# Residual rows fetched two blocks ahead, a norm taken one batch ahead, and one set of factors for three blocks

## The diff under test

Three places change. The norm of the projections (squares, root, scaling) for batch b+2 is done at the end of batch b, and for batch 1 ahead of batch 0; the loops over batches are written out. The sync engine issues the residual rows of block t+2 ahead of y of block t+2, and no longer those of t+1 behind it. The last layer norm's factors of blocks 4, 5 and 6 are computed in one set after the last gather, and those of block 7 after them.

```diff
 # projections, sync
+            if not last:
+                load_x(b + 2, B)
             store(K)
             store(KR)
-            if not last:
-                load_x(b + 2, B)
...
-        with sp.Fori(0, B - 2) as b:
+        for b in range(B - 2):
 # gpsimd
-                if j == 0 and not last:
-                    ahead.norm(pool, b + 1)
+                if j == 3 and b + 2 < B:
+                    ahead.norm(pool, b + 2)
...
+        ahead.norm(pool, 1)
         early(pool)
 # scalar
         transposed(0)
+        ahead.squares(act, 1)
...
-            if not last:
-                act.wait_ge(rms_step, b * 3 + 3)
-                ahead.squares(act, b + 1)
...
             if not last:
                 transposed(b + 1)
+            if b + 2 < B:
+                ahead.squares(act, b + 2)
             act.wait_ge(rot_ready, b * 2 + 2)
             high(b, QR, rot[:, 1, :])
 # vector
         dve.wait_ge(st_done, B * DMA)
+        ahead.normalise(dve, 1)
...
             middle(b, KR)
-            if not last:
-                ahead.normalise(dve, b + 1)
             split(b, Q, ring[NOPEQ % 3][:], dve_rel)
...
             middle(b, QR)
+            if b + 2 < B:
+                ahead.normalise(dve, b + 2)
 # vector, gpsimd, scalar, tensor: with Fori(0, B - 1) -> for b in range(B - 1)
 # output stage, sync
             for t in range(NBLK):
                 if t + 2 < NBLK:
+                    sp.wait_ge(x1_in[t % 2], (t // 2 + 1) * DMA)
+                    sp.dma_start(acc[:, (t + 2) * TT:(t + 3) * TT, :], rows(x1, t + 2)).then_inc(x1_in[t % 2], DMA)
                     load_y(t + 2)
-                if 1 <= t and t + 1 < NBLK:
-                    sp.wait_ge(x1_in[(t + 1) % 2], (t + 1) // 2 * DMA)
-                    sp.dma_start(acc[:, (t + 1) * TT:(t + 2) * TT, :], rows(x1, t + 1)).then_inc(x1_in[(t + 1) % 2], DMA)
                 if t + 2 < NE:
                     load_w(t + 2)
 # experts
+    LATE = EARLY // TT
+    FACTORS = [(t, t + 1) for t in range(LATE)] + [(LATE, NBLK - 1), (NBLK - 1, NBLK)]
...
             for t in range(NBLK):
                 gather(t)
-                if t >= 1:
+                if 1 <= t <= LATE:
                     rsqrt(t - 1)
-            rsqrt(NBLK - 1)
+            for n in range(LATE, len(FACTORS)):
+                rsqrt(n)
 # scalar
-                if k in finish_at:
+                if k in finish_at and finish_at[k] - 2 * TT < EARLY:
                     normalise(finish_at[k] - 2 * TT)
-            for i in range(max(finish_at.values()) + 1, NCOL + 2 * TT):
-                normalise(i - 2 * TT)
+            for s in range(EARLY, NCOL):
+                normalise(s)
```

More of the change, by code:

```diff
@@ L730, in batch @@
             for j in range(4):
-                if j == 0 and not last:
-                    ahead.norm(pool, b + 1)
+                if j == 3 and b + 2 < B:
+                    ahead.norm(pool, b + 2)
                 pool.wait_ge(m_ready, b * 4 + (j + 1))
                 pool.tensor_tensor(part[:, j, 2, :], r1[:, j, :], part[:, j, 1, :], ALU.subtract).then_inc(l_ready, 1)
+        ahead.norm(pool, 1)
         early(pool)
-        with pool.Fori(0, B - 1) as b:
+        for b in range(B - 1):
             batch(b, False)
@@ L773, in batch @@
                 transposed(b + 1)
+            if b + 2 < B:
+                ahead.squares(act, b + 2)
             act.wait_ge(rot_ready, b * 2 + 2)
             high(b, QR, rot[:, 1, :])
-        with act.Fori(0, B - 1) as b:
+        for b in range(B - 1):
             batch(b, False)
@@ L823, in batch @@
             middle(b, QR)
-        with dve.Fori(0, B - 1) as b:
+            if b + 2 < B:
+                ahead.normalise(dve, b + 2)
+        for b in range(B - 1):
             batch(b, False)
@@ L878, in batch @@
                 transposes(b + 1, False)
-        with pe.Fori(0, B - 1) as b:
+        for b in range(B - 1):
             batch(b, False)
@@ L1813, in col_of, with factors_of_col @@
         return n if n < EARLY else n - NTILE if n >= ENDS[-1] else None
+    LATE = EARLY // TT
+    FACTORS = [(t, t + 1) for t in range(LATE)] + [(LATE, NBLK - 1), (NBLK - 1, NBLK)]
+    MOST = TT * max(hi - lo for lo, hi in FACTORS)
+    def factors_of_col(s):
+        return next(n for n, (lo, hi) in enumerate(FACTORS) if s < hi * TT)
     def tile_of_col(s):
@@ L1826, in sem @@
             return ctx.enter_context(nc.semaphore("ex_" + name))
-        eps, mhalf = sb("eps", [P, TT]), sb("mhalf", [P, TT])
+        eps, mhalf = sb("eps", [P, MOST]), sb("mhalf", [P, MOST])
         rows = flat.rearrange("p (n d) -> p n d", d=D)
@@ L1838, in experts @@
         hT_hi, hT_lo = sb("hT_hi", [P, 2, DC, P], F32R), sb("hT_lo", [P, 2, DC, P], F32R)
-        zero = sb("zero", [P, TT])
+        zero = sb("zero", [P, MOST])
         psX, psH = ([ps(f"{n}{i}") for i in range(2)] for n in ("psX", "psH"))
@@ L1921, in gather, with rsqrt @@
                                                 bass.IndirectOffsetOnAxis(ap=idx[:, k, s:s + 1], axis=0)).then_inc(y_back[s % (GRING // TOPK)], DMA)
[L1923 to L1930, removed]
+            def rsqrt(n):
+                lo, hi = FACTORS[n]
+                pool.wait_ge(mv_ready, hi * TT)
+                cols, w = slice(lo * TT, hi * TT), (hi - lo) * TT
+                pool.tensor_tensor(ve[:, cols], mv[:, cols, 1], eps[:, 0:w], ALU.add).then_inc(rs_step, 1)
+                pool.wait_ge(rs_step, n + 1)
+                pool.tensor_tensor(rstd[:, cols], ve[:, cols], mhalf[:, 0:w], ALU.pow).then_inc(rs_step2, 1)
+                pool.tensor_tensor(nm[:, cols], zero[:, 0:w], mv[:, cols, 0], ALU.subtract).then_inc(rs_step2, 1)
+                pool.wait_ge(rs_step2, 2 * n + 2)
                 pool.tensor_tensor(nb[:, cols], nm[:, cols], rstd[:, cols], ALU.mult).then_inc(rs_ready, 1)
@@ L1943, in normalise @@
                     return
-                act.wait_ge(rs_ready, s // TT + 1)
+                act.wait_ge(rs_ready, factors_of_col(s) + 1)
                 nc.scalar.activation(acc[:, s, :], acc[:, s, :], ACT.Identity, bias=nb[:, s:s + 1],
```

## What the kernel has to compute

```python
x = layernorm(x + linear_attention(x))
xn = rmsnorm(x, w_ln1)                      # x / (sqrt(mean(x*x)) + eps) * w
kv, q = xn @ W_kvd, xn @ W_qd
k = cat(kv @ W_ku, rope(xn @ W_ropek)); qq = cat(q @ W_qu, rope(q @ W_ropeq)); v = kv @ W_vu
x2 = x + softmax(causal(qq k^T / 4)) @ v @ W_o
out = layernorm(x + x2 + moe(rmsnorm(x2, w_ln2)))
```

## Baseline

| what | value |
|---|---|
| time, median of 3 (lowest to highest) | 1645.71 us (1642.74 to 1647.85) |
| profiled execution: its own time, its span | 1645.33 us, 1643.6 us |
| TensorE busy, share of the span | 1477.7 us, 90% |
| VectorE busy | 1022.4 us, 62% |
| ScalarE busy | 755.2 us, 46% |
| GpSimd busy | 326.3 us, 20% |
| mean granted TensorE clock | 0.942 |

### One profiled run, no edit

One profiled execution on the slowest core, in us unless ns is written; L12 is line 12 of the kernel. 1 busy time (PEld: TensorE's weight loads), 2 busy tenths in 40 slices (PEclk: granted clock), 3 DMA queues, 4 the chain that ended last, 5 costly groups with the idle time before them and its releaser, 6 DMA issues. The chain is left out here.

```text
span 1643.6 us, 25970 instructions
## 1 busy us (share of the span) xinstructions
PE 1477.7 (90%) x8925; PEld 995.6 (61%) x8925; DVE 1022.4 (62%) x1829; ACT 755.2 (46%) x1772; POOL 326.3 (20%) x406
## 2 busy tenths in 40 slices
PE   6899999999998768699999999986988789999993
PEld 5677787886886544244444444432347667888882
DVE  6628428338334487877777677664426766568776
ACT  3512422323231234057777777764755333555543
POOL 3100100010010243200000000000017567206236
PEclk9999999999998989599999999997999789999996
DMA  4000100100002168714424324381235314435434
GB/s 144 26 26 1 51 26 0 51 0 26 27 25 62 51 229 270 232 47 92 99 70 99 94 69 106 88 272 51 72 110 190 131 62 156 143 105 182 126 104 128
DMA packets 101518, 157.95 MB, mean 96 GB/s; under 512 B 14324, under 2 KB 76148, under 8 KB 97828
## 3 DMA queue, kind: packets, MB, share of 16 engines
q1 hardware_dynamic: 95148, 139.75, 28.2%
q0 software_dynamic: 6144, 16.79, 3.2%
q10 hardware_dynamic: 120, 0.02, 0.0%
HBM read 89.97 MB, written 66.06 MB: 95 GB/s over the span
## 5 line engine op out<-in xcount | busy, mean ns | idle before, releaser
L1104 DVE TENSOR_REDUCE sm_mx<-sm_psMax 128x2 f32<-128x1024 f32 (+3 forms) x384 | 354.0, 954 | 144.7 <-PE sm_psMax L1209 71.1
L1170 ACT ACTIVATE pt<-sm_psS 128x512 f32<-128x512 f32 (+3 forms) x768 | 340.4, 494 | 157.0 <-PE sm_psS L1272 120.6
L1269 PE MATMUL sm_psS<-sm_qs,sm_ks 99*128 99x512 bf16 (+3 forms) x768 | 228.5, 330 | 24.1 <-DMA sm_qs<-sm_mt 21.0
L1206 PE MATMUL sm_psMax<-sm_ks,sm_qs 96*128 96x512 bf16 (+3 forms) x768 | 215.2, 343 | 17.6 <-DVEq L1095 10.9
L1269 PEld LDWEIGHTS sm_psS<-sm_qs,sm_ks 99*128 99x128 bf16 x768 | 72.5, 97 | 186.5 <-ACT pt L1170 122.1
L1251 PE MATMUL sm_psO<-pt,sm_vp 128*32 128x512 f32 (+3 forms) x1536 | 163.5, 498 | 0.4 <-ACT sm_yb L1143 0.4
L1206 PEld LDWEIGHTS sm_psMax<-sm_ks,sm_qs 96*128 96x128 bf16 x768 | 72.8, 101 | 73.8 <-DVE sm_mx L1104 24.7
L474 PE MATMUL psX<-xs,kf 128*128 128x257 f32 x512 | 115.9, 380 | 0.0
L526 PE MATMUL psX<-kx,qf 128*128 128x256 f32 x512 | 114.1, 384 | 0.0
L1272 PE MATMUL sm_psS<-sm_mask_t,sm_ident 128*128 128x128 bf16 x512 | 107.9, 221 | 0.0
L526 PEld LDWEIGHTS psX<-kx,qf 128*128 128x128 f32 x512 | 98.5, 193 | 14.5
(11 more groups left out here) (267 smaller groups left out, 2842.9 us busy)
## 6 DMA issues: line engine op xcount, KB each, us to landing
x_slots<-sm_clear SPq DMA_DIRECT2D x2, 4864.0 KB, 21.6
qf<-x_slots SPq DMA_DIRECT2D x76, 128.0 KB, 2.1
y_slots<-qf SPq DMA_DIRECT2D x76, 128.0 KB
v_rows<-lp_vs SPq DMA_DIRECT2D x4, 2048.0 KB, 12.3
sm_vp<-v_rows SPq DMA_DIRECT2D x16, 512.0 KB
y_cols<-sm_yb SPq DMA_DIRECT2D x32, 256.0 KB, 2.4
qf<-y_cols SPq DMA_DIRECT2D x8, 1024.0 KB, 5.7
k_parts<-qf SPq DMA_DIRECT2D x24, 256.0 KB, 2.8
```

The costliest lines, as they stand in the source:

```text
L1104: dve.tensor_reduce(mx[par][:, part, i, 2 * jj:2 * jj + 2], psA[u % 2][:, :, 0:w], AX.X, ALU.max).then_inc(max_used, 1)
L1170: nc.scalar.activation(pt[:, k % 3, j, 0:n], psB[(k * GH + j) % 3][:, 0:n], ACT.Exp).then_inc(e_ready, 1)
L1206: last = pe.matmul(psA[u % 2][:, a, 0:w], q[0:QK_ROWS, j, i * P:(i + 1) * P], kk[0:QK_ROWS, j, part * HALF:part * HALF + w], start=True, s ...
L1269: done = pe.matmul(psB[(k * GH + j) % 3][:, 0:n], ks[g][:, j, i * P:(i + 1) * P], qs[g][:, j, q0:q0 + n], start=True, stop=not diagonal)
```

## Timing with the edit

Run time went down by 0.53%.

| | before | after |
|---|---|---|
| median of 11 runs each | 1648.38 us (1642.74 to 1651.03) | 1640.43 us (1635.88 to 1642.71) |
| ratio after to before, 95% interval | | 0.9947 [0.9936, 0.9958] |
| profiled execution: its own time, its span | 1645.33, 1643.6 us | 1642.06, 1640.3 us |
| mean granted TensorE clock | 0.942 | 0.944 |

What follows compares the result with a forecast made beforehand. VectorE was taken to set the projections' pace; gains in three successive stretches add: projections 7 us, output stage 3, end 1, together 11. 1645.7 less 11 gives 1634.7, so 1635 us was expected, between 1627 and 1642.

Steps and rivals of the forecast that it cites:

- Projections, 7 us forecast: Projections: VectorE sets the pace; batches 0 and 1 win 1.6 to 3 us each, batch 2 about 5; net 7 us.
- the 1.8 us for the first normalising: Projections: normalising done once ahead of batch 0 delays the first rotation by an estimated 1.8 us.
- its price of 3.95 us: Projections: normalising the next batch takes VectorE 3.95 us and stays on VectorE when moved to the batch's end.
- Output stage, 3 us forecast: Output stage: VectorE's waits for residual rows shrink, one block about 2 us earlier, two later blocks waiting less; 3 us counted.
- the 2 us: Output stage: VectorE waits 5.17 us for one block's rows; TensorE's product ends at 1244.13, so 1245.32 comes about 2 us earlier.
- The clause on y: Output stage: the loads remain, and the residual rows now stand ahead of the next block's y in the queue; no size.
- End of the kernel, 1 us forecast: Kernel's end: gathers win 3.5 us, but ScalarE has three blocks' sums behind one set, so about 1 us remains.
- The way to the other side: Rival: written-out loops stall queues 4 us in each of four batches, plus a last store burst; near 1651 us; slower 0.04.

## Looking back

### Why the prediction came out, and the terms that were off

The forecast was 11 us less, 1635 us within 1627 to 1642; measured were 8.7 us less and 1640.43 us, a ratio of 0.9947 [0.9936, 0.9958]. The main cause is that the change shortens three stretches that follow one another, none of which has the whole. With one part alone the kernel took 2.8 us less (the norm of the projections a batch ahead, 0.9983 [0.9966, 1.0000]), 5.3 us less (the residual rows two blocks ahead, 0.9968 [0.9953, 0.9983]) and 2.0 us less (the factors of three blocks in one set, 0.9988 [0.9973, 1.0004]). They add to 10.1 us, but each is known to some 2.5 us only, so which part is the largest the times do not show. That the projections and the end of the kernel are shorter is shown by their stretches in the traces, 3.8 and 3.1 us (in eight traces the projections took 107.7 to 111.0 us with the norm ahead and 114.4 to 114.7 without, and from TensorE's last product to the end it took 19.2 to 20.1 us with one set of factors and 22.4 to 23.4 without); that the rows bring time is shown by their timing.

The sum came close in part by luck: the projections brought 3.2 us less than forecast, and the end 2.1 us more through a wait that the forecast did not know of. The 1635 us were also counted from 1645.7, the median of three runs, where eleven gave 1648.4.

**Projections, 7 us forecast, 3.8 in the trace.** The forecast was that VectorE sets the pace, that batches 0 and 1 win 1.6 to 3 us each and batch 2 about 5, and that the first normalising, now ahead of batch 0, costs 1.8 us. VectorE's intervals between first rotations went from 26.76, 28.33 and 26.69 us to 25.45, 25.46 and 21.26, so they won 1.3, 2.9 and 5.4. The first is a little under the forecast. Of the 2.9, 1.6 us come from the clock: before, VectorE waited for TensorE's projection of this batch, which took 8.70 us at a granted clock of 0.81 where the others took 7.13. With the norm ahead such a projection is off the path: in the run with the early load told below one took 8.77 us, and the interval stayed at 25.4. The last batch grew by 0.6 us: ScalarE now comes early enough to wait 2.77 us for the store of v.

The step that failed is the 1.8 us for the first normalising, which counted VectorE's part and took its rows to be there. The first rotation comes 17.06 us after the first turning instead of 11.83, 5.2 us late. The squares ahead of it need batch 1's rows, whose load stands in the sync engine's queue behind the attention's last store, which waits for the attention's last layer norm: issued at 560.58, the rows kept ScalarE idle for 3.28 us, until 568.36, while before the squares came later in ScalarE's order, without a wait and off the path. With that load put ahead of the store the first rotation came after 13.7 us, 1.9 us later than before and so what the forecast had counted, and the projections took 107.66 us instead of 110.61: 6.8 us less than before, against the forecast's 7.

The forecast let the normalising keep its price of 3.95 us in its new place. At the end of a batch the eight operations took 4.05 us, where GpSimd makes the low parts beside them (a 1024-wide subtraction of 2.13 us, begun at 598.87, with the scaling from 598.93). Ahead of batch 0 they took 3.22 us, beside small fills on GpSimd, and in the attention, with GpSimd idle, 2.19. The Trainium skill (SBUF — State Buffer, Summary: rules for kernel authors) says that VectorE in a two-port mode and GpSimd block each other, the later one until the earlier ends; the trace agrees in size, 4.05 - 2.19 = 1.9 us against GpSimd's 2.13, though no run here took GpSimd's work away.

**Output stage, 3 us forecast.** The forecast took 2 us from the block whose rows came late, capped by TensorE's product, and noted that the rows now stand ahead of y. The product ends at 1244.13 us and the additions begin at 1245.32, 1.2 us later; the 2 us hold only if the first of the four additions run while the product still does, which they did after: VectorE's twelve waits there are for the product. In the one pair of traces the stage did not get shorter at all (114.30 and 114.65 us), and from that pair alone one would call the term wrong. The timing says otherwise: with the rows' part alone the kernel took 5.3 us less, at least 2.8 by the interval (the medians lie 3.9 apart).

The other traces fit this without proving it: over the four with the rows ahead (114.65, 109.55, 114.44, 109.82 us) the stage takes 112.1 us in the mean, over the four without (114.30, 112.07, 117.96, 114.56) 114.7, which is 2.6 us less, but each group by itself scatters over 5 to 6 us. Up to the first routing step, which falls into the sixth of the eight blocks, it takes 60.5 to 61.1 us with the rows ahead and 60.5, 61.6, 63.3 and 64.7 without. The two longest have the lowest granted clock, 0.88 and 0.87, against 0.92 to 0.95 in the other six; so part of this difference may be the clock and not the wait for the rows. The rest of the stage, in which no trace shows a wait for the rows, takes either 49 or 53 to 54 us, and which of the two goes with the block in whose product a low-clock stretch falls. In the twelve runs with the rows' part alone the mean granted clock was 0.9427, in the 35 of before 0.9408. Whether the rows ahead save the waits themselves, or bring the low-clock stretches to better places, or both, is open.

The clause on y was right as to the wait (TensorE's waits for y grew from 2.0 to 7.8 us) and of little weight as to time: with y issued first again they fell to 3.8 us, and the part up to the first routing step took 60.7 us where it had taken 60.9. The Trainium skill (DMA: Bandwidth & Descriptors, Queues, rings and completion order) says that descriptors on one engine are consumed in ring order; the trace agrees, in that y was waited for 7.8 us behind 512 KB of rows and 3.8 us ahead of them, with nothing else changed.

**End of the kernel, 1 us forecast, 3.1 in the trace.** GpSimd's gathers did lose the two interruptions (the last one starts at 1624.72 instead of 1628.97, 4.3 us earlier against 3.5 forecast), and ScalarE behind the set did take most of it back: its 16 columns run without a gap for 7.97 us, and its last pass ends 15.91 us after TensorE's last product instead of 16.35, 0.4 us won (0.7 in the mean of four traces of each kind). So the 1 us forecast for what was foreseen was about right. What was not foreseen lies behind it: once the last store had landed, the kernel before still waited 2.9 us on TensorE's queue, and with the new factors 0.2 us, in four traces of each kind. This is shown to go with the factors' part, and not explained: it is a gain by luck, and no run was made to find its cause.

**The way to the other side.** Loops written out that stall the queues, 4 us in each batch, did not come: with the loops alone written out the ratio was 1.0001 [0.9984, 1.0017] and the projections took 114.69 us instead of 114.43. The forecast counted eight loop passes; they are fourteen, three on each of four engines and two on the sync engine.

### What to carry to other kernels

Work moved ahead of a loop needs its inputs earlier too: follow its load back to the place where the queue issues it, and to what stands before it there. When the shift of waits in one pair of traces contradicts the timing, take the length of the stretch from several traces before a term is called zero or won, above all where the granted clock has low stretches. A wait that is traded for another on the same stretch is judged by that stretch's length and not by the sum of the waits.

### What the runs showed of the hardware

The same last part of the output stage, from the first routing step on, took 48.8 to 49.1 us in three traces and 53.0 to 53.8 us in five, at a mean granted clock of 0.72 to 0.75. In the three short ones the last block's product (16 products of 128x256) ran in 3.70 us and that of the block ahead of it in 5.4 to 6.0, with a stretch at the low level of the clock in it; in the five long ones the last took 6.3 to 6.5 us and the one ahead 3.70. So the block in which a low-clock stretch fell went with 4 to 5 us of this part; no run tests whether it is the cause. VectorE's eight scalings of 128x256 took 2.19 us with GpSimd idle and 3.95 to 4.05 us with a GpSimd subtraction of 2.13 us begun just ahead of them; its cast of 128x1024 took 0.69 us or, beside such subtractions, 1.60 to 2.50. The root of 12 columns on GpSimd took 2.30 us, that of four 1.01 to 1.20 and that of eight 1.64: by an estimate from these, about 0.4 us and 0.16 us a column. The six stores of 512 KB at the end of the kernel before landed 2.9 to 3.7 us after their issue, and the end of the kernel could come 0.2 or 2.9 us behind that.
